# A DLRM tower with a three-layer CIN: half of the adding tree done by accumulating DMAs, small matmuls spread over the quad

## The chip, the cores and the metric

One core of one Trainium2 chip. The metric is the device time of the whole kernel in microseconds, median of several runs. Beside the times there is one profiled execution, from which all rows below come.

## The reference, cut to what matters

```
e = stack([tbl_f[ids[:, f]] for f in range(39)], axis=1)     # (1024, 39, 16), tables of 1000 to 125000 rows
# CIN, three layers; x0 = e, width 128 each, batch 1024, D = 16
out0 = einsum('bid,bjd,ijs->bsd', x0, x0,   w0) + b0         # i, j < 39
out1 = einsum('bid,bjd,ijs->bsd', x0, out0, w1) + b1         # i < 39, j < 128
out2 = einsum('bid,bjd,ijs->bsd', x0, out1, w2) + b2
z = concat([sum_d(out1), sum_d(out2)], axis=1)               # (1024, 256)
h = relu(concat([z, dense_ctx]) @ W_top1 + b_top1)           # 512
h = relu(h @ W_top2 + b_top2)                                # 256
y = h @ W_top3                                               # (1024, 1)
```

All in float32.

## The kernel before, in words

A point is a pair (sample, d); there are 1024 x 16 = 16384 of them. A **block** is 128 points (8 samples), a **quad** is 4 blocks (512 points), and there are 32 quads. Eight quads are a segment. In a quad the work of five engines overlaps over neighbouring quads.

*Lookups.* GpSimd gathers the embedding rows of quad q+2 by 11 indirect DMAs (L270), after a small copy of the indices (L282). SyncE stores them to `xt` in DRAM (L202), transposed and twice over, and loads from there `xrow` (L212), `fields` (L216) and the seven tiles of `pairs` (L220), 117 x 512 each.

*Layer 0.* The products x_i x_j are symmetric, so 20 distances k of (i, i+k) do, three distances in a tile: 7 tiles. VectorE multiplies `pairs` by `fields` in place (`product`, L557), and TensorE multiplies by `w0` into `pv` (`layer0`, L302), two rows of the profile per matmul. ScalarE copies the result to `vh` rounded to fp32r (`keep_v`, L454), and VectorE makes the rest `vl` (`split_v`, L563).

*Layer 1, the bulk.* For one block TensorE makes v^T w1 for all 39 fields (`post`): the fields stand in 10 groups of 4 (group 8 has 3), each group fills one PSUM bank of `pt` by three fp32r matmuls of 512 columns (L318, L319, L320: high by high, high by low, low by high). There are 5 banks, used in turn. A field's 128 columns are then scaled per partition by x[point, field] and added up over the fields. ScalarE does the scaling of groups 0 to 3 and 5 to 8 (`scale`, L464), 31 activations per block, into 32 leaves of `m` (leaf 31 holds the bias b1). VectorE scales groups 4 and 9 and adds them onto the leaves of groups 2 and 7 in the same instruction (L574, four per group). Then VectorE adds the leaves by a tree (`add`, L593): 16 leaves onto 16 (128x2048), 8 onto 8, 4 onto 4, 2 onto 2, and the last into `y`. `m` has two halves, used by blocks in turn; ScalarE starts a block when the block before the last is summed.

*Gram.* Layer 2 and both sums over d need only y^T times x on each sample: `xd` is x spread over 8 samples by a mask (`diagonal`, L601), and one matmul of 320 columns per block (`gram`, L328) gives g, copied by ScalarE (`keep_g`, L471). Once per segment layer 2 runs as 39 matmuls of 256 columns (`layer2`, L339), in the first quad of the next segment.

*Order.* All engines follow an order written by hand. TensorE's quad has 40 slots, one per group; four tables say after which slot the other matmuls stand: `L0_AT` (layer-0 tiles of quad q+1), `GRAM_AT` (grams of quad q-1), `TURN_X_AT` (the four transposes of x, L294) and `LAYER2_AT`. ScalarE's copies follow one slot behind. On VectorE the order within a block is the tree of the block before, with the scaling of group 4 in its middle, then products, then the scaling of group 9. GpSimd does nothing but lookups, and waits for `xt` to be stored before it starts those of the next quad.

Of the kernel before, what the change touches and what calls it, by code (L numbers as in the profile page):

```python
# [14 lines left out]
F = 39  # L15
# [5 lines left out]
QBLOCKS = 4  # L21
# [26 lines left out]

LEAVES = 32
STEPS = 5  # L50
# [15 lines left out]
def bass_dlrm_cin_tower(nc, t):  # L66

    with ExitStack() as ctx:
# [87 lines left out]
        dve_scaled = sem("dve_scaled")  # L156
        summed = sem("summed")
# [105 lines left out]
        @block.gpsimd  # L263
        def _(pool):
            pool.wait_ge(idx_ready, 1)

            def lookups(par, rows):

                for n in range(LOOKUPS):
                    nc.gpsimd.indirect_dma_start(  # L270
                        out=looked[:, par, n, :], out_offset=None, in_=t["tables"],
                        in_offset=bass.IndirectOffsetOnAxis(ap=rows[:, n:n + 1], axis=0),
                    ).then_inc(looked_up[par], 16)

            for q in range(2):
                lookups(q, idx[:, q * LOOKUPS:(q + 1) * LOOKUPS])

            with pool.Fori(1, QUADS // 2) as j:
                for par in range(2):
                    q = 2 * j + par  # L280
                    pool.wait_ge(looked_up[par], j * (16 * LOOKUPS))
                    nc.gpsimd.tensor_copy(idx_now[:, par, :], idx[:, bass.ds(q * LOOKUPS, LOOKUPS)]).then_inc(idx_staged, 1)  # L282
                    pool.wait_ge(xt_stored, (q - 1) * STORED)
                    pool.wait_ge(idx_staged, q - 1)
                    pool.sem_inc(lookups_begun, 1)
                    lookups(par, idx_now[:, par, :])
# [252 lines left out]
        def _(dve):  # L539
# [38 lines left out]
            def add(q, c, step, first=False):  # L578

                b, half = q * QBLOCKS + c, LEAVES >> (step + 1)  # L580
                mm = m[:, c % 2, :, :]
                if step == 0:
                    dve.wait_ge(act_scaled, (b + 1) * NA + RING)
                    dve.wait_ge(dve_scaled, (b + 1) * ND + 1)
                else:
                    dve.wait_ge(summed, (b + 2) * STEPS + step)
                if step < STEPS - 1:
                    out, a, e = mm[:, 0:half, :], mm[:, 0:half, :], mm[:, half:2 * half, :]
# [126 lines left out]
```

## Time and profile before

| | us |
|---|---|
| median of 3 runs | 1406.49 (1403.73 to 1408.94) |
| profiled execution, its own time | 1408.65 |
| its span | 1406.5 |

| engine | busy, us | share | instructions |
|---|---|---|---|
| PE (TensorE, matmul) | 1296.5 | 92% | 5072 |
| ACT (ScalarE) | 1146.9 | 82% | 4186 |
| DVE (VectorE) | 1099.8 | 78% | 1957 |
| POOL (GpSimd) | 472.5 | 34% | 386 |

The granted TensorE clock is at 0.996 of full speed over the span. The DMA engines move 57 GB/s in the mean. Times in a row of the timeline are in microseconds from the start of the span. An instruction on TensorE overlaps the next, so costs there are read from start to start.

### The profile page before, as it was taken

How to read it: one execution, taken by the hardware profiler on the slowest of the kernel's cores; microseconds unless marked ns; L12 is line 12 of the kernel's file. 1: busy time of each engine (PE TensorE's matmuls, PEld its weight loads, DVE VectorE, ACT ScalarE, POOL GpSimd, SP SyncE). 2: the span in 40 equal slices, each digit the busy share in tenths (PEclk: the TensorE clock that was granted, in tenths of full speed). 3: DMA queues.
4: the chain of work that ended last, by engine and by line, in shares of the span. 5: the costliest groups of instructions: out<-in, count | busy, mean ns of one | idle time of the engine just before them, and what ended most of it. 6: DMA issues, size and time to landing. Idle time of an engine off the chain costs nothing.

```text
span 1406.5 us, 22673 instructions
## 1 busy us (share of the span) xinstructions
PE 1296.5 (92%) x5072; PEld 929.0 (66%) x5072; DVE 1099.8 (78%) x1957; ACT 1146.9 (82%) x4186; POOL 472.5 (34%) x386
## 2 busy tenths in 40 slices
PE   1899999999999999999999999999999999999898
PEld 0566666766676666666686666666677666666653
DVE  3588988888768888888858888898867898888810
ACT  1699888988778988889858889999868999898912
POOL 7775433333432333444421444443313440000000
PEclk9999999999999999999999999999999999999999
DMA  5632222222112222222112222212221211211000
GB/s 172 160 81 53 57 56 63 64 64 64 41 28 62 64 64 63 53 56 52 49 47 63 55 56 53 53 50 57 61 63 38 52 51 55 59 57 33 1 1 0
DMA packets 60217, 79.86 MB, mean 57 GB/s; under 512 B 12859, under 2 KB 25936, under 8 KB 60156
## 3 DMA queue, kind: packets, MB, share of 16 engines
q1 hardware_dynamic: 46504, 72.91, 18.0%
q0 software_dynamic: 11264, 2.70, 2.4%
q10 hardware_dynamic: 2388, 3.60, 0.8%
q8 instruction: 20, 0.33, 0.1%
q14 instruction: 41, 0.34, 0.1%
HBM read 74.00 MB, written 5.12 MB: 56 GB/s over the span
## 4 chain that ended last, share of the span: by engine, by line
PE 59%; ACT 23%; DVE 8%; issue 7%; POOL 1%; DMA 1%; ACTq 0%; SPq 0%; DVEq 0%
ACT m L464 21%; PE pv L302 12%; PE pt L318 11%; PE pt L320 11%; PE pt L319 11%; PE px L339 5%; PE pg L328 5%; DVE m L593 5%; DVE m L574 3%; ACT g L471 1%; PE px L294 1%; PE pt L415 1%; POOL looked L270 1%; PE pt L351 1%; PE pt L353 1%
## 5 line engine op out<-in xcount | busy, mean ns | idle before, releaser
L464 ACT ACTIVATE m<-pt,x 128x128 f32<-128x128 f32 x3968 | 1085.6, 477 | 163.5 <-PE pt L320 154.4
L318 PE MATMUL pt<-w1h,vh 128*128 128x512 f32 (+1 forms) x1280 | 631.0, 493 | 34.0 <-DVE m L574 32.1
L270 POOL DMA_INDIRECT looked<-tables_dram,idx_now x330 | 432.3, 1310 | 674.3 <-DMA xt_dram<-looked 579.5
L593 DVE TENSOR_TENSOR m<-m 128x2048 f32<-128x2048 f32 (+3 forms) x512 | 591.7, 1156 | 13.2
L320 PE MATMUL pt<-w1h,vl 128*128 128x512 f32 (+1 forms) x1280 | 499.6, 390 | 0.0
L319 PE MATMUL pt<-w1l,vh 128*128 128x512 f32 (+1 forms) x1280 | 499.0, 390 | 0.0
L574 DVE SCALAR_TENSOR_TENSOR m<-pt,x,m 128x128 f32<-128x128 f32 x1024 | 287.5, 344 | 182.5 <-PE pt L320 180.7
L318 PEld LDWEIGHTS pt<-w1h,vh 128*128 128x128 f32 x1280 | 241.0, 188 | 151.7 <-issue 56.7
L319 PEld LDWEIGHTS pt<-w1l,vh 128*128 128x128 f32 x1280 | 242.2, 189 | 99.7 <-issue 52.2
L320 PEld LDWEIGHTS pt<-w1h,vl 128*128 128x128 f32 x1280 | 240.9, 188 | 51.6
L302 PE MATMUL pv<-pairs,w 117*128 117x512 f32 x448 | 231.1, 599 | 4.7 <-DVE pairs L557 4.7
L557 DVE TENSOR_TENSOR pairs<-pairs,fields 117x512 f32<-117x512 f32 x224 | 145.7, 685 | 7.3 <-DMA pairs<-xt_dram 7.3
L328 PE MATMUL pg<-xd,y 128*128 128x320 f32 x256 | 96.2, 457 | 40.1 <-ACT g L471 28.2
L302 PEld LDWEIGHTS pv<-pairs,w 117*128 117x128 f32 x448 | 84.9, 192 | 23.4 <-DVE pairs L557 5.9
L328 PEld LDWEIGHTS pg<-xd,y 128*128 128x128 f32 x256 | 43.3, 189 | 70.1 <-ACT g L471 24.3
L339 PE MATMUL px<-g,w 128*128 128x256 f32 x312 | 76.2, 388 | 0.6 <-ACT g L471 0.6
L471 ACT ACTIVATE g<-pg 128x320 f32 (+1 forms) x128 | 70.4, 550 | 3.5 <-PE pg L328 3.5
L339 PEld LDWEIGHTS px<-g,w 128*128 128x128 f32 x312 | 60.6, 195 | 11.7 <-issue 1.5
L601 DVE TENSOR_TENSOR xd<-x,mask 128x1280 f32<-128x1280 f32 x32 | 47.5, 1485 | 0.0
L593 DVE TENSOR_TENSOR y<-m 128x128 f32<-128x128 f32 x128 | 37.4, 292 | 9.6
L294 PE MATMUL px<-ident,xrow 39*128 39x39 f32 x128 | 14.3, 238 | 25.4 <-DMA xrow<-xt_dram 25.4
L454 ACT ACTIVATE vh<-pv,b 128x512 fp32r<-128x512 f32 x32 | 25.3, 791 | 13.6 <-PE pv L302 13.6
(38 smaller groups left out, 169.6 us busy)
## 6 DMA issues: line engine op xcount, KB each, us to landing
pairs<-xt_dram SPq DMA_DIRECT2D x224, 234.0 KB
fields<-xt_dram SPq DMA_DIRECT2D x32, 234.0 KB
looked<-tables_dram,idx_now POOLq DMA_INDIRECT x330
xt_dram<-looked SPq DMA_DIRECT2D x64, 53.6 KB
xrow<-xt_dram SPq DMA_DIRECT2D x32, 78.0 KB
xt_dram<-looked SPq DMA_DIRECT2D x32, 48.8 KB
pairs<-wt_dram SPq DMA_DIRECT2D x2, 512.0 KB, 4.8
w<-w_dram ACTq DMA_DIRECT2D x1, 409.5 KB
```

What stands on the lines that cost most here:

```text
L270: nc.gpsimd.indirect_dma_start(out=looked[:, par, n, :], out_offset=None, in_=t["tables"], in_offset=bass.IndirectOffsetOnAxis(ap=rows[:, ...
L302: pe.matmul(pv[:, :], w0[:, tile, :], pairs[0:ROWS, tile, :], start=(tile == 0), stop=(tile == TILES - 1)).then_inc(pairs_used, 1)
L318: pe.matmul(out, vh[:, par, pts], w1h[:, cols], start=True, stop=False)
L319: pe.matmul(out, vh[:, par, pts], w1l[:, cols], start=False, stop=False)
L320: pe.matmul(out, vl[:, par, pts], w1h[:, cols], start=False, stop=True).then_inc(t_ready, 1)
L328: pe.matmul(pg[:, 0:FX * BLOCK_SAMPLES], y[:, c, :], xd[:, c, :, :].rearrange("p i b -> p (i b)"), start=True, stop=True).then_inc(g_made, 1)
L339: mm = pe.matmul(pz, w2[:, i, :], g[:, i, :], start=(i == 0), stop=(i == F - 1))
L464: ins = nc.scalar.activation(m[:, c % 2, leaf(i), :], pt[:, n % BANKS, k * S:(k + 1) * S], ACT.Copy, scale=x[:, par, c, i:i + 1])
L471: nc.scalar.activation(g[:, :, bass.ds(k * QSAMPLES + c * BLOCK_SAMPLES, BLOCK_SAMPLES)], pg[:, 0:FX * BLOCK_SAMPLES].rearrange("p (i b) - ...
L557: nc.vector.tensor_tensor(pairs[0:ROWS, tile, :], pairs[0:ROWS, tile, :], fields[:, par, :], ALU.mult).then_inc(pairs_ready, 1)
L574: ins = nc.vector.scalar_tensor_tensor(mm, pt[:, n % BANKS, k * S:(k + 1) * S], x[:, par, c, i:i + 1], mm, ALU.mult, ALU.add)
L593: nc.vector.tensor_tensor(out, a, e, ALU.add).then_inc(summed, 1)
```

## The change

The adding tree is cut. Its first step (16 leaves onto 16) is gone from VectorE. In its place GpSimd issues two DMAs per block that copy within SBUF and add onto what is there (`accum_op=ALU.add`): `add_low`, leaves 8 to 15 onto 0 to 7, as soon as groups 0 to 4 are scaled, and `add_high`, leaves 24 to 31 onto 16 to 23, when the whole block is scaled. VectorE then adds 16 to 23 onto 0 to 7 and goes on with 4, 2 and 1 leaves: four steps.

GpSimd's program becomes a row of quads: the copy of the indices, then in each block two lookups, `add_low`, one lookup, `add_high`. For this the lookups run one quad further ahead (q+3).

VectorE's order in a block is new: products or the diagonal, scaling of group 4, the additions of the block before, scaling of group 9.

TensorE's tables are new: tiles of layer 0 every five slots from slot 1 to 31, grams after slots 3, 8, 13 and 18, the transposes after slot 5, layer 2 by two matmuls after each of slots 20 to 39.

```diff
-STEPS = 5
+STEPS = 4
-L0_AT = {14: 0, 16: 1, 18: 2, 20: 3, 22: 4, 24: 5, 28: 6}
-GRAM_AT = {2: 0, 5: 1, 8: 2, 12: 3}
-TURN_X_AT = 10
-LAYER2_AT = {15 + 2 * n: range(3 * n, 3 * n + 3) for n in range(F // 3)}
+L0_AT = {1 + 5 * n: n for n in range(TILES)}
+GRAM_AT = {3: 0, 8: 1, 13: 2, 18: 3}
+TURN_X_AT = 5
+LAYER2_AT = {20 + n: range(2 * n, min(2 * n + 2, F)) for n in range(20)}
...
+            def add_low(q, c):
+                b = q * QBLOCKS + c
+                pool.wait_ge(act_scaled, b * NA + ACT_GROUPS.index(3) + 1 + RING)
+                pool.wait_ge(dve_scaled, b * ND + 1 + 1)
+                pool.sem_inc(additions_begun, 1)
+                pool.dma_start(m[:, c % 2, 0:8, :], m[:, c % 2, 8:16, :], accum_op=ALU.add).then_inc(low_added[c], 16)
+
+            def add_high(q, c):
+                b = q * QBLOCKS + c
+                pool.wait_ge(act_scaled, (b + 1) * NA + RING)
+                pool.wait_ge(dve_scaled, (b + 1) * ND + 1)
+                pool.sem_inc(additions_begun, 1)
+                pool.dma_start(m[:, c % 2, 16:24, :], m[:, c % 2, 24:32, :], accum_op=ALU.add).then_inc(high_added[c], 16)
+
+            def quad(q, par, before, looks=True):
+                n = 0
+                if looks:
+                    stage(q + 3, 1 - par, before)
+                for c in range(QBLOCKS):
+                    for add, count in ((add_low, 2), (add_high, 1)):
+                        if looks:
+                            for _ in range(min(count, LOOKUPS - n)):
+                                lookup(1 - par, idx_now[:, 1 - par, :], n)
+                                n += 1
+                        add(q, c)
...
             def add(q, c, step, first=False):
-                b, half = q * QBLOCKS + c, LEAVES >> (step + 1)
+                b, n = q * QBLOCKS + c, 8 >> step
                 mm = m[:, c % 2, :, :]
                 if step == 0:
-                    dve.wait_ge(act_scaled, (b + 1) * NA + RING)
-                    dve.wait_ge(dve_scaled, (b + 1) * ND + 1)
+                    dve.wait_ge(low_added[c], (q + 1) * 16)
+                    dve.wait_ge(high_added[c], (q + 1) * 16)
...
+                other = mm[:, 16:24, :] if step == 0 else mm[:, n:2 * n, :]
+                out = mm[:, 0:n, :]
...
-                nc.vector.tensor_tensor(out, a, e, ALU.add).then_inc(summed, 1)
+                nc.vector.tensor_tensor(out, mm[:, 0:n, :], other, ALU.add).then_inc(summed, 1)
...
                 for c in range(QBLOCKS):
-                    if sums:
-                        add(*before, 0)
-                    if c == 3 and ahead > 0:
-                        split_v(q + 1, 1 - par)
-                    if sums:
-                        add(*before, 1)
-                        add(*before, 2)
-                    scale(q, par, c, 4)
-                    if sums:
-                        add(*before, 3)
-                        add(*before, 4, first)
-                    if c < 3 and ahead > 0:
+                    if c < 2 and ahead > 0:
                         product(q + 1, 1 - par, 2 * c + 2)
-                        if c < 2:
-                            product(q + 1, 1 - par, 2 * c + 3)
+                        product(q + 1, 1 - par, 2 * c + 3)
+                    if c == 1 and ahead > 0:
+                        product(q + 1, 1 - par, 6)
                     if c == 2:
                         diagonal(q, par, n == 0)
                     if c == 3 and ahead > 1:
                         product(q + 2, par, 0)
+                    scale(q, par, c, 4)
+                    if c == 3 and ahead > 0:
+                        split_v(q + 1, 1 - par)
+                    if c > 0 or n > 0:
+                        for step in range(STEPS):
+                            add(*before, step, n == 0 or (n == 1 and c == 0))
+                    if c == 3 and ahead > 1:
                         product(q + 2, par, 1)
                     scale(q, par, c, 9)
```

What this makes of the order on three engines. First VectorE, from the scaling of group 9 in block 1 to that in block 2 of the second quad. Before:

```order
L574 SCALAR_TENSOR_TENSOR m<-pt,x,m 128x128 x3
L593 TENSOR_TENSOR m<-m 128x2048 [waits dve_scaled,act_scaled]
L593 TENSOR_TENSOR m<-m 128x1024 [waits summed]
L593 TENSOR_TENSOR m<-m 128x512 [waits summed]
L574 SCALAR_TENSOR_TENSOR m<-pt,x,m 128x128 [waits t_ready,act_scaled,x_ready]
L574 SCALAR_TENSOR_TENSOR m<-pt,x,m 128x128 x3
L593 TENSOR_TENSOR m<-m 128x256 [waits summed]
L593 TENSOR_TENSOR y<-m 128x128 [waits g_made,summed]
L557 TENSOR_TENSOR pairs<-pairs,fields 117x512 [waits pairs_in6,fields_in]
L601 TENSOR_TENSOR xd<-x,mask 128x1280 [waits g_made,x_ready]
L574 SCALAR_TENSOR_TENSOR m<-pt,x,m 128x128 [waits t_ready,act_scaled,x_ready]
```

The same stretch of the change:

```order
L616 SCALAR_TENSOR_TENSOR m<-pt,x,m 128x128 x3
L643 TENSOR_TENSOR xd<-x,mask 128x1280 [waits g_made,x_ready]
L616 SCALAR_TENSOR_TENSOR m<-pt,x,m 128x128 [waits t_ready,act_scaled,x_ready]
L616 SCALAR_TENSOR_TENSOR m<-pt,x,m 128x128 x3
L635 TENSOR_TENSOR m<-m 128x1024 [waits high_added1,low_added1]
L635 TENSOR_TENSOR m<-m 128x512 [waits summed]
L635 TENSOR_TENSOR m<-m 128x256 [waits summed]
L635 TENSOR_TENSOR y<-m 128x128 [waits g_made,summed]
L616 SCALAR_TENSOR_TENSOR m<-pt,x,m 128x128 [waits t_ready,act_scaled,x_ready]
```

The additions have moved behind the scaling of group 4, stand in one piece, and the first of them waits for two DMAs; the last row, the scaling of group 9, stands right behind them.

GpSimd, half of the body of its loop. Before (one of the two quads in the body):

```order
L282 ISA [waits looked_up0]
L282 COPY idx_now<-idx 117x11
L283 ISA
L270 DMA looked<-tables_dram,idx_now 117x16 [waits xt_stored,idx_staged]
L270 DMA looked<-tables_dram,idx_now 117x16 x10
```

In the change, the first block of a quad and the start of the second:

```order
L281 ISA
L272 DMA looked<-tables_dram,idx_now 117x16 [waits xt_stored,idx_staged]
L272 DMA looked<-tables_dram,idx_now 117x16
L288 ISA
L289 ISA [waits act_scaled]
L291 DMA m<-m 128x1024 [waits dve_scaled]
L272 DMA looked<-tables_dram,idx_now 117x16
L296 ISA
L297 ISA [waits act_scaled]
L299 DMA m<-m 128x1024 [waits dve_scaled]
L272 DMA looked<-tables_dram,idx_now 117x16 x2
```

Every DMA of the additions waits for ScalarE and VectorE, and lookups stand between them.

TensorE, slots 30 to 32 of a quad, where block 3 begins. Before:

```order
L318 MATMUL pt<-w1h,vh 128x512
L319 MATMUL pt<-w1l,vh 128x512
L320 MATMUL pt<-w1h,vl 128x512
L318 MATMUL pt<-w1h,vh 128x512
L319 MATMUL pt<-w1l,vh 128x512
L320 MATMUL pt<-w1h,vl 128x512
L318 MATMUL pt<-w1h,vh 128x512
L319 MATMUL pt<-w1l,vh 128x512
L320 MATMUL pt<-w1h,vl 128x512
```

In the change:

```order
L360 MATMUL pt<-w1h,vh 128x512
L361 MATMUL pt<-w1l,vh 128x512
L362 MATMUL pt<-w1h,vl 128x512
L344 MATMUL pv<-pairs,w 128x512
L360 MATMUL pt<-w1h,vh 128x512
L361 MATMUL pt<-w1l,vh 128x512
L362 MATMUL pt<-w1h,vl 128x512
```

The last layer-0 tile now stands in block 3 (`layer0` is L344 of the change, the groups L360 to L362).

## Rows read from the trace of the kernel before

**Rows 1.** The page, part 1: busy us, share, instructions.

```profile
PE 1296.5 (92%) x5072; PEld 929.0 (66%) x5072; DVE 1099.8 (78%) x1957; ACT 1146.9 (82%) x4186; POOL 472.5 (34%) x386
```

**Rows 2.** Timeline of PE, three sets of transposes: start us, us, instruction.

```profile
615.33 0.44 PE L294 MATMUL px<-ident,xrow 39*128 39x39 f32 x4
...
693.45 0.43 PE L294 MATMUL px<-ident,xrow 39*128 39x39 f32 x4
...
747.86 0.44 PE L294 MATMUL px<-ident,xrow 39*128 39x39 f32 x4
```

**Rows 3.** Chain of waits, shares by line, 596 to 616 and 618 to 634.

```profile
by line: ACT m L464 62.9%; issue 10.3%; PE pg L328 8.1%; PE pt L318 5.6%; PE pt L320 3.6%; PE pt L319 3.5%; ACT g L471 3.4%; PE px L294 1.9%; ACT vh L454 1.2%; ACTq L471 0.6%; ACTq L181 0.2%; ACTq L462 0.2%
...
by line: PE pv L302 35.0%; PE pt L319 22.6%; PE pt L320 22.6%; PE pt L318 22.5%
```

**Rows 4.** Timeline of PE, single matmuls; in brackets idle time before and releaser.

```profile
603.58 0.50 PE L318 MATMUL pt<-w1h,vh 128*128 128x512 f32 x1 [0.95 <-DVE m L574]
...
606.34 0.40 PE L320 MATMUL pt<-w1h,vl 128*128 128x512 f32 x1
...
607.35 0.39 PE L319 MATMUL pt<-w1l,vh 128*128 128x512 f32 x1
...
607.81 0.39 PE L318 MATMUL pt<-w1h,vh 128*128 128x512 f32 x1
...
608.52 0.39 PE L318 MATMUL pt<-w1h,vh 128*128 128x512 f32 x1
...
618.91 0.39 PE L320 MATMUL pt<-w1h,vl 128*128 128x512 f32 x1
...
620.24 0.39 PE L319 MATMUL pt<-w1l,vh 128*128 128x512 f32 x1
```

**Rows 5.** Timeline of ACT, blocks 3 and 0.

```profile
597.36 12.39 ACT L464 ACTIVATE m<-pt,x 128x128 f32<-128x128 f32 x47
609.39 0.69 ACT L471 ACTIVATE g<-pg 128x320 f32 x1
```

**Rows 6.** Groups of DVE by form: count, busy us, mean ns, idle before.

```profile
L593 DVE TENSOR_TENSOR m<-m 128x2048 f32<-128x2048 f32 x128 | 293.4, 2292 | 5.5
L574 DVE SCALAR_TENSOR_TENSOR m<-pt,x,m 128x128 f32<-128x128 f32 x1024 | 287.5, 344 | 182.5 <-PE pt L320 180.7 <-ACT m L464 1.8
...
L593 DVE TENSOR_TENSOR m<-m 128x1024 f32<-128x1024 f32 x128 | 156.5, 1223 | 3.3
L557 DVE TENSOR_TENSOR pairs<-pairs,fields 117x512 f32<-117x512 f32 x224 | 145.7, 685 | 7.3 <-DMA pairs<-xt_dram 7.3
...
L593 DVE TENSOR_TENSOR m<-m 128x512 f32<-128x512 f32 x128 | 88.6, 692 | 4.4
...
L593 DVE TENSOR_TENSOR m<-m 128x256 f32<-128x256 f32 x128 | 53.3, 416 | 0.0
...
L593 DVE TENSOR_TENSOR y<-m 128x128 f32<-128x128 f32 x128 | 37.4, 292 | 9.6
```

**Rows 7.** Timeline of POOL, two lookups.

```profile
607.25 2.36 POOL L270 DMA_INDIRECT looked<-tables_dram,idx_now  x1 [0.30 <-issue]
609.92 0.99 POOL L270 DMA_INDIRECT looked<-tables_dram,idx_now  x1 [0.30 <-issue]
```

**Rows 8.** Timeline of POOL and of SP: a last lookup, and SyncE's next store.

```profile
37.10 0.99 POOL L270 DMA_INDIRECT looked<-tables_dram,idx  x1 [0.30 <-issue]
...
39.50 1.18 SPq L202 DMA_DIRECT2D xt_dram<-looked  x3
```

**Rows 9.** DMA view: queue by share, then issues with KB and us to landing.

```profile
q1 hardware_dynamic: 46504, 72.91, 18.0%
...
pairs<-wt_dram SPq DMA_DIRECT2D x2, 512.0 KB, 4.8
...
b<-b_dram ACTq DMA_DIRECT2D x2, 0.5 KB, 3.5
```

**Rows 10.** Timeline of DVE beside rows 7.

```profile
606.46 4.28 DVE L593 TENSOR_TENSOR m<-m 128x2048 f32<-128x2048 f32 x3
```

More of the change, by code:

```diff
@@ L156, in bass_dlrm_cin_tower @@
         dve_scaled = sem("dve_scaled")
+        additions_begun = sem("additions_begun")
+        low_added = [sem(f"low_added{c}") for c in range(QBLOCKS)]
+        high_added = [sem(f"high_added{c}") for c in range(QBLOCKS)]
         summed = sem("summed")
@@ L264, in _, with lookup, stage @@
         def _(pool):
+            def lookup(par, rows, n):
+                nc.gpsimd.indirect_dma_start(
+                    out=looked[:, par, n, :], out_offset=None, in_=t["tables"],
+                    in_offset=bass.IndirectOffsetOnAxis(ap=rows[:, n:n + 1], axis=0),
+                ).then_inc(looked_up[par], 16)
+            def stage(q, par, before):
+                pool.wait_ge(looked_up[par], before * (16 * LOOKUPS))
+                nc.gpsimd.tensor_copy(idx_now[:, par, :], idx[:, bass.ds(q * LOOKUPS, LOOKUPS)]).then_inc(idx_staged, 1)
+                pool.wait_ge(xt_stored, (q - 1) * STORED)
+                pool.wait_ge(idx_staged, q - 1)
+                pool.sem_inc(lookups_begun, 1)
@@ L265, in _ @@
             pool.wait_ge(idx_ready, 1)
-            def lookups(par, rows):
+            for par in range(2):
                 for n in range(LOOKUPS):
[L270 to L286, printed above, removed]
+                    lookup(par, idx[:, par * LOOKUPS:(par + 1) * LOOKUPS], n)
@@ L288, in _ @@
+            stage(2, 0, 1)
+            for n in range(LOOKUPS):
+                lookup(0, idx_now[:, 0, :], n)
+            pool.wait_ge(consts_in, 16 * 6)
+            quad(0, 0, 1)
+            with pool.Fori(0, (QUADS - 4) // 2) as j:
+                quad(2 * j + 1, 1, j + 2)
+                quad(2 * j + 2, 0, j + 2)
+            quad(QUADS - 3, 1, 0, looks=False)
+            quad(QUADS - 2, 0, 0, looks=False)
+            quad(QUADS - 1, 1, 0, looks=False)
         @block.tensor
```

8 lines of the change are left out of this document (2 added, 6 removed).

## The prediction

> **What bounds the kernel now.** I read the busy shares first [rows 1]: TensorE (PE) is at 92%, but ScalarE (82%) and VectorE (78%) are close enough that each can hold it in places. So the next view is one period of the loop. The transposes of x mark the quads [rows 2]: 615.33 to 693.45 is two plain quads, 39.06 us each; the next interval, 54.41 us, is a quad that also carries layer 2. There are 27 plain intervals and 3 of the second kind between the first transpose of the loop and the last; with the first and the last quad they are all 32.
>
> Then the chain of waits, cut at two stretches of one quad [rows 3]. From 596 to 616 (block 3 and block 0 of the next quad) ScalarE's scaling holds 62.9% of it, and gram matmuls another 8.1%. From 618 to 634 (blocks 1 and 2) it is PE alone, line by line, with 35.0% for layer 0. The reader is to see that the bound changes sides within a quad. The reason is in the costs of the pieces. On PE [rows 4] one group of three 512-wide matmuls takes 0.71 us (607.81 to 608.52), so I count 0.705; the 384-wide one three quarters, 0.53. A layer-0 tile between two groups: 618.91 to 620.24 is 1.33, less the 0.47 that two of three steps take anyway: 0.86. A gram by the same count: 606.34 to 607.35, 1.01 less 0.47: 0.54. The four transposes 0.44 [rows 2]. ScalarE starts one 128x128 scaling every 0.256 us (47 of them from 597.36 to 609.39) [rows 5], and has 31 per block: 7.9 us.
>
> PE's own work in a block is therefore 9 x 0.705 + 0.53 = 6.9 us and what is laid between. Before: block 0 has 3 grams, 8.5; block 1 a gram, the transposes and 3 tiles, 10.5; block 2 has 4 tiles, 10.3; block 3 nothing, 6.9. Sum 36.2 (36.1 before rounding), while the quad takes 39.06. **The missing 2.9 us per quad** lie where PE has least of its own work: in block 3 and block 0 it runs ahead of ScalarE (7.9 us and the copies of v and g), fills its ring of banks and waits. One of the waits ends with VectorE instead: 0.95 us at 603.58 [rows 4], since the long additions stand ahead of the scaling of a group.
>
> **The spreading** moves nothing between engines: still 7 tiles, 4 grams, 1 set of transposes. Block 0 now has 2 tiles, 2 grams and the transposes, 10.1; block 1 has 2 and 2, 9.7; block 2 has 2 tiles, 8.6; block 3 one tile, 7.8. ScalarE's 7.9 us fits under three of them; in block 3, with the copy of v, it is some 0.6 us late, and four banks of 0.7 us cover that. If nothing else holds, the quad falls to PE's 36.1. Layer 2 goes from 13 sets of three to 20 sets of two: more changes between kinds of matmul, fewer waits in the first half. I count these 3 quads as unchanged.
>
> **The additions** [rows 6]. VectorE had per block 2.29 + 1.22 + 0.69 + 0.42 + 0.29 = 4.9 us. The first goes (293.4 us in all), the other four stay: 2.62 and gaps, 2.7. The 16-leaf step and the bottom half are done by two accumulating DMAs of 8 leaves each, 128 x 4 KB = 512 KB. So VectorE is freed by 9.2 us a quad, which takes away the 0.95 us wait; a freer VectorE is not worth more by itself.
>
> What is new is **a closed loop**. GpSimd's second DMA of a block waits for VectorE's scaling of group 9; VectorE's additions wait for its landing; and group 9 of the next block stands behind these additions in VectorE's order. Call L the time from that scaling's end to the start of the additions. One turn is L + 2.7 + 1.12 (four scalings, 287.5 us / 256). In block 3 one product of 0.65 (145.7 / 224) stands in it too. Per quad: 4L + 15.9. Behind the waiting DMA on GpSimd stand only lookups, which have a quad of time to spare; behind the waiting additions stands group 9, for whose bank PE's group 4 of the next block waits. The loop is as fast as PE at L = 5.05 and eats the whole gain at L = 5.8 (15.9 + 23.2 = 39.1).
>
> **L is not in the trace of before**; its parts are bounded thus. Issue by GpSimd: 0.99 us, an undisturbed lookup [rows 7]. From there to the release of a waiting engine: the last lookup ends at 38.09, SyncE goes on at 39.50 [rows 8], 1.4. The bytes: a 512 KB load took 4.8 from issue to landing and a 0.5 KB one 3.5 [rows 9], so one pass over 512 KB is 1.3. An accumulation has to read its destination as well, two passes, 2.6. With 0.1 for the wake-up, L = 5.1. Low end: one pass, 3.8. High end: three passes that do not overlap, at the mean rate of the SyncE queue: 18.0% of 16 x 1406.5 us for 72.91 MB is 18 GB/s per engine, 1.82 us for its 32.8 KB; 5.5 in all, L = 8.0. I take the middle since all three parts have near rows and only the second pass is argued.
>
> The Trainium skill has a price for the second pass (Collectives: The Full Stack, Part 3, why link rate is missed): reduce-scatter runs at half the rate of all-gather, 31 against 62 GB/s on two engines, because an add needs two source reads, not because the adder is slow. By that estimate the bytes cost 2.1 us, L = 4.6, and the loop would lie under PE's 36.1. No run here shows it.
>
> **Sum.** At L = 5.1 the loop takes 36.3 us, PE 36.1. The two are a tie, and loads of pairs share the DMA engines with the additions, so I add 0.3: 36.6. Saved: 2.46 x 27 = 66 us. First quad: tile 0 is asked for at slot 1 and the first addition stands behind 13 lookups, so I count no gain there. The last quad has no tiles and no transposes; there the loop (4 x 8.9) is a little longer than ScalarE's work: 1 us lost. The end is hidden by the hidden layer. 1408.65 - 66 + 1 = 1343.6 on the profiled execution's own time; that time is 2 us over the median, so I say **1343 us**.
>
> **Rivals.**
> (a) The gain is partly eaten, L from 5.3 to 5.7: 37.1 to 38.7 a quad, 1357 to 1400. For it: collisions with 2 KB packets of the loads; the SyncE queue alone keeps the 16 engines busy for 18.0% of the span [rows 9], and does so in bursts.
> (b) The loop is closed too tightly: the second of the two DMAs lands late in every block, L over 5.8, and the kernel is **slower**. At L = 6.2 the quad is 40.7, 1408.65 + 44 = 1453; at the high end of 8.0 it is 47.9, near 1660. For it: no row shows an accumulating DMA at all. Against it: the DMAs come in whole 4 KB rows per partition, and the two of a block are issued about half a block, 4.5 us, apart, so they hardly overlap.
> (c) The issue on GpSimd is held by VectorE. Lookups show it: the one at 607.25 took 2.36 us, not 0.99, and ended 0.86 after the 2.29 us addition that started at 606.46 [rows 7, 10]. Right behind the scaling of group 9 VectorE has a product or the diagonal in every block. If the accumulating DMA is held like a lookup, 4 x 0.65 us go into the loop: 36.3 + 2.6 = 38.9, 1404, no change.
> The Trainium skill (SBUF — State Buffer, Who interferes with whom) says that a VectorE instruction with two SBUF inputs contends with a GpSimd instruction that reads SBUF, not with one that only writes it. The trace agrees for lookups, which read their indices. The new DMAs read no indices, so by that rule (c) does not happen.
> (d) PE is not freed though the loop fits: ScalarE then waits for its buffer of m in place of VectorE's scalings, and plain quads stay near 39. 1400 to 1420.
>
> **Chances.** Forecast (1325 to 1357) 0.48; (a) 0.17; (c) 0.08; (b) 0.20; (d) 0.07. A measurement of this kernel tells about 0.5% from no change, that is 7 us. Faster: 0.48 + 0.17 = 0.65. Same: (c) and part of (d), 0.11. Slower: (b) and the rest, 0.24. The range reaches from PE's floor (1408.65 - 78 = 1330, and a little for a cheaper first quad) to L = 6.2: 1325 to 1450. Below it I leave 0.03, above it 0.15. The sure parts alone (forecast and (a)) span 1325 to 1400.
>
> **What would show each step.** Transposes of x 36 to 37 us apart: spreading and loop as said. A chain of waits with PE lines in all four blocks, and layer 0 in each. The group 128x2048 of VectorE gone, four sizes left. The accumulating DMA in the list of issues with about 4 to 4.5 us to landing (L less the wake-up and what of GpSimd's time lies before its start). If VectorE's additions mostly wait for that DMA and group 9 comes right behind them, the loop decides; if they wait for it and PE still has no gap, the loop is hidden. I am wrong if the second DMA needs over 5.8 us, or if GpSimd is late with it because of lookups, which the waits of GpSimd and the spacing of its issues would show.

## Result and profile after

| | before | changed |
|---|---|---|
| median, us | 1406.5 (1403.7 to 1409.0) | **1393.1** (1389.6 to 1397.1) |
| ratio | 1 | 0.9905, interval 0.9883 to 0.9927 |
| span of the profiled execution | 1406.5 | 1392.1 |

The kernel is 13.4 us faster, a little under 1%. 65 had been forecast. First the page of the changed kernel: part 1, two DMA queues of part 3, the chain by line of part 4, groups of part 5, one issue of part 6.

```profile
PE 1307.0 (94%) x5072; PEld 927.4 (67%) x5072; DVE 823.5 (59%) x1829; ACT 1131.4 (81%) x4186; POOL 638.3 (46%) x642
...
q0 software_dynamic: 48128, 136.93, 53.6%
q1 hardware_dynamic: 46504, 72.91, 17.0%
...
DMA m<-m 26%; DVE m L635 13%; ACT m L506 11%; PE pt L360 7%; PE pt L362 6%; PE pt L361 6%; PE px L381 5%; PE pv L344 4%; DVE m L616 2%; PE pg L370 2%; DVE y L635 1%; POOL looked L272 1%; PE pt L457 1%; ACT vh L496 1%; PE pt L393 1%
...
L635 DVE TENSOR_TENSOR m<-m 128x1024 f32<-128x1024 f32 (+2 forms) x384 | 299.9, 781 | 252.7 <-DMA m<-m 243.9
...
L616 DVE SCALAR_TENSOR_TENSOR m<-pt,x,m 128x128 f32<-128x128 f32 x1024 | 288.0, 344 | 206.9 <-PE pt L362 120.4
...
m<-m POOLq DMA_DIRECT2D x256, 512.0 KB, 5.2
```

VectorE is freed as planned (78% in [rows 1], now 59%; the 128x2048 additions of [rows 6] are gone), yet a quarter of the chain is now the accumulating DMA, and VectorE's additions stand idle 243.9 us for it. The DMA queue of GpSimd keeps the engines busy for half the span. The transposes of x, as in [rows 2]:

```profile
613.03 0.44 PE L336 MATMUL px<-ident,xrow 39*128 39x39 f32 x4
...
651.05 0.44 PE L336 MATMUL px<-ident,xrow 39*128 39x39 f32 x4
```

A plain quad takes 38.0 us here, where 36.6 was forecast and 39.06 was measured before. One turn of the loop in it, from VectorE's timeline and GpSimd's:

```profile
610.26 1.12 DVE L616 SCALAR_TENSOR_TENSOR m<-pt,x,m 128x128 f32<-128x128 f32 x4
611.30 1.28 DVE L599 TENSOR_TENSOR pairs<-pairs,fields 117x512 f32<-117x512 f32 x2
613.20 1.13 DVE L616 SCALAR_TENSOR_TENSOR m<-pt,x,m 128x128 f32<-128x128 f32 x4 [0.61 <-PE pt L362]
616.73 1.23 DVE L635 TENSOR_TENSOR m<-m 128x1024 f32<-128x1024 f32 x1 [2.41 <-DMA m<-m]
```

```profile
611.99 0.87 POOL L299 DMA_DIRECT2D m<-m  x1 [4.58 <-DVE m L616]
```

The scaling of group 9 ends at 611.38. GpSimd, idle for 4.58 us and waiting for just that, starts to issue at 611.99: 0.61 us. The additions start at 616.73, so L = 5.35. L is, as in the prediction, the time from the end of that scaling to the start of the additions. The four of this quad are 5.35, 6.13, 5.25 and 5.17; their sum is 21.9, and 21.9 + 15.9 = 37.8. Over 105 turns between 180 and 1230 us the median L is 5.46 (wake-up 0.61, issue 0.91, the start of the issue to the additions 4.84), the mean 5.73. In most turns the profile names ScalarE (L506) and not VectorE as what released this DMA. But ScalarE's last scaling of the block ended 1.6 to 4.7 us before the issue, differently in each turn, while the scaling of group 9 ended about 0.6 us before it in 99 of the 100 turns of plain quads. So it is VectorE that the DMA waits for, as the loop says.

The line of the second DMA says what of L is the DMA:

```profile
L299 POOL DMA_DIRECT2D m<-m x128: 836/907/976, 60.3 to 1324.1; - x128
...
DMA to landing us min/median/max: 4.3/4.5/7.7
```

The second place is the start. These two stretches hold the same 434 matmuls on TensorE, up to quad 3, before and after (columns: us, busy per engine with counts, granted clock, DMA share, GB/s):

```profile
40.00:160.00 120.00, 110.28 (x434) 79.97 (x434) 98.00 (x177) 104.18 (x387) 75.11 (x63) 0.99 0.38 99
```

```profile
40.00:174.00 134.00, 117.84 (x434) 83.83 (x435) 72.46 (x162) 102.27 (x381) 70.10 (x70) 0.91 0.77 173
```

14 us more for the same work, at twice the DMA share. The granted clock is at 0.91 in place of 0.99: TensorE runs part of it at the lower of its two levels (1.2 and 2.4 GHz) after it has stood idle, and the matmuls there last 0.63 us in place of 0.40. One such place, from TensorE's timeline; from 74 to 78 us the granted clock is 0.50:

```profile
73.87 0.80 PE L360 MATMUL pt<-w1h,vh 128*128 128x512 f32 x1 [3.22 <-DVE m L616]
74.46 0.63 PE L361 MATMUL pt<-w1l,vh 128*128 128x512 f32 x1
```

So the waits cost twice. Of the 14 us TensorE is idle 6.4 longer (16.2 against 9.7), and busy 7.6 longer with the same matmuls.

Where each kernel spends its time, from the last matmul of the first group of each quad (us). "Plain" is the mean of the 25 plain quads from 3 on; all kernels but the first two are experiments below.

| | quads 0, 1, 2 | quad 3 starts | plain quad | with layer 2 | quad 31 starts |
|---|---|---|---|---|---|
| before | 39.5, 39.2, 38.8 | 159.9 | 39.06 | 54.5 | 1299.8 |
| changed | 49.4, 43.7, 39.5 | 173.6 | 37.89 | 53.9 | 1282.5 |
| e1, spreading alone | 45.9, 37.8, 37.8 | 162.7 | 37.80 | 53.0 | 1266.7 |
| e2, DMAs alone | 46.8, 44.8, 39.5 | 173.3 | 39.57 | 55.9 | 1330.5 |
| e3, lower half alone | 43.6, 36.4, 36.3 | 157.2 | 36.24 | 53.1 | 1222.7 |
| e5, copies | 47.8, 36.1, 36.1 | 162.2 | 36.08 | 53.3 | 1224.3 |
| e6, small loads | 45.5, 37.5, 38.1 | 164.7 | 37.00 | 53.9 | 1251.3 |
| e8, both late | 54.0, 49.1, 50.8 | 196.3 | 48.91 | 61.0 | 1602.0 |
| e12, half size | 44.4, 37.2, 36.3 | 160.1 | 36.24 | 53.1 | 1225.5 |

Against before the changed kernel loses 13.7 us up to quad 3, wins 31.0 from there to quad 31, and loses 3.0 at the end: 14.3, the difference of the spans.

### The profile page after: what moved, and what is told of

It is laid out like the page before. It is cut to its first block, busy times and chain, and to the rows that moved or that the text cites. A ratio compares the mean times of both kernels' runs of the same rounds, so it can differ in the third digit from the quotient of the medians.

```text
span 1392.1 us, 23289 instructions
## 1 busy us (share of the span) xinstructions
PE 1307.0 (94%) x5072; PEld 927.4 (67%) x5072; DVE 823.5 (59%) x1829; ACT 1131.4 (81%) x4186; POOL 638.3 (46%) x642
## 3 DMA queue, kind: packets, MB, share of 16 engines
q0 software_dynamic: 48128, 136.93, 53.6%
## 4 chain that ended last, share of the span: by engine, by line
PE 33%; DMA 26%; DVE 17%; ACT 12%; issue 8%; POOL 1%; DVEq 0%; ACTq 0%; SPq 0%; POOLq 0%
DMA m<-m 26%; DVE m L635 13%; ACT m L506 11%; PE pt L360 7%; PE pt L362 6%; PE pt L361 6%; PE px L381 5%; PE pv L344 4%; DVE m L616 2%; PE pg L370 2%; DVE y L635 1%; POOL looked L272 1%; PE pt L457 1%; ACT vh L496 1%; PE pt L393 1%
## 5 line engine op out<-in xcount | busy, mean ns | idle before, releaser
L506 ACT ACTIVATE m<-pt,x 128x128 f32<-128x128 f32 x3968 | 1069.6, 464 | 167.1 <-DVE y L635 92.3
L360 PE MATMUL pt<-w1h,vh 128*128 128x512 f32 (+1 forms) x1280 | 639.1, 499 | 37.9 <-DVE m L616 20.2
L362 PE MATMUL pt<-w1h,vl 128*128 128x512 f32 (+1 forms) x1280 | 501.1, 391 | 0.0
L635 DVE TENSOR_TENSOR m<-m 128x1024 f32<-128x1024 f32 (+2 forms) x384 | 299.9, 781 | 252.7 <-DMA m<-m 243.9
L272 POOL DMA_INDIRECT looked<-tables_dram,idx_now x330 | 363.5, 1101 | 125.9 <-issue 125.6
L360 PEld LDWEIGHTS pt<-w1h,vh 128*128 128x128 f32 x1280 | 242.2, 189 | 187.2 <-ACT m L506 61.7
L299 POOL DMA_DIRECT2D m<-m x128 | 114.6, 895 | 473.1 <-ACT m L506 282.6
L361 PEld LDWEIGHTS pt<-w1l,vh 128*128 128x128 f32 x1280 | 243.5, 190 | 91.2 <-issue 50.8
L362 PEld LDWEIGHTS pt<-w1h,vl 128*128 128x128 f32 x1280 | 242.2, 189 | 52.4
L344 PE MATMUL pv<-pairs,w 117*128 117x512 f32 x448 | 233.3, 604 | 11.1 <-DVE pairs L599 11.1
L291 POOL DMA_DIRECT2D m<-m x128 | 126.2, 986 | 76.8 <-DVE m L616 53.9
L344 PEld LDWEIGHTS pv<-pairs,w 117*128 117x128 f32 x448 | 86.4, 193 | 35.2 <-issue 10.4
L370 PE MATMUL pg<-xd,y 128*128 128x320 f32 x256 | 90.3, 434 | 1.9 <-ACT g L513 1.9
L513 ACT ACTIVATE g<-pg 128x320 f32 (+1 forms) x128 | 76.8, 600 | 2.9 <-PE pg L370 2.9
L370 PEld LDWEIGHTS pg<-xd,y 128*128 128x128 f32 x256 | 47.3, 190 | 9.7 <-issue 4.1
L635 DVE TENSOR_TENSOR y<-m 128x128 f32<-128x128 f32 x128 | 37.4, 292 | 10.9 <-DVE m L635 0.2
## 6 DMA issues: line engine op xcount, KB each, us to landing
xt_dram<-looked SPq DMA_DIRECT2D x64, 53.6 KB
```

What stands on the lines that cost most here:

```text
L272: nc.gpsimd.indirect_dma_start(out=looked[:, par, n, :], out_offset=None, in_=t["tables"], in_offset=bass.IndirectOffsetOnAxis(ap=rows[:, ...
L291: pool.dma_start(m[:, c % 2, 0:8, :], m[:, c % 2, 8:16, :], accum_op=ALU.add).then_inc(low_added[c], 16)
L344: pe.matmul(pv[:, :], w0[:, tile, :], pairs[0:ROWS, tile, :], start=(tile == 0), stop=(tile == TILES - 1)).then_inc(pairs_used, 1)
L360: pe.matmul(out, vh[:, par, pts], w1h[:, cols], start=True, stop=False)
L361: pe.matmul(out, vh[:, par, pts], w1l[:, cols], start=False, stop=False)
L362: pe.matmul(out, vl[:, par, pts], w1h[:, cols], start=False, stop=True).then_inc(t_ready, 1)
```

## Experiments

Theory: the loop (scaling of group 9, second DMA, additions) sets the plain quad, 4L + 15.9, and L is longer than forecast; the start is a loss of its own. Rivals: TensorE or ScalarE holds the quad anyway; the additions by DMA are innocent and the spreading disappoints.

### Each part alone: e1, e2, e3

e1 is the kernel before with the four new tables. e2 is the change with the four old ones. e3 keeps only the first DMA of a block; VectorE adds the upper 8 leaves itself:

```diff
-                    for add, count in ((add_low, 2), (add_high, 1)):
+                    for add, count in ((add_low, 3),):
...
+                    nc.vector.tensor_tensor(mm[:, 16:24, :], mm[:, 16:24, :], mm[:, 24:32, :], ALU.add).then_inc(summed, 1)
```

> The kernel before with nothing but the four new tables (tiles, grams, transposes, layer 2); VectorE does the whole tree as before. Theory A (the loop through the accumulating DMA is what holds the changed kernel's plain quad at 37.9 us): without it the quad falls to what PE needs or to VectorE's own work (34.1 us busy in a quad of 39.0 before), so 36.1 to 37.2 us per plain quad; the first quad still loses some 7 us to tile 0 being asked for at slot 1. 1355 to 1370 us, faster than the change. Rival B (VectorE is relieved by the change and that is what made the 1.1 us per quad; spreading alone gives nothing, since the long additions keep standing ahead of the scaling of groups 4 and 9): plain quad near 39, 1405 to 1415 us.

> The changed kernel with the four tables of before: the additions by DMA alone, no spreading. Theory A: tiles clump in blocks 1 and 2 (10.5 and 10.3 us of PE), and in blocks 3 and 0 the loop takes 5.4 + 3.8 (+ 0.65) = 9.2 to 9.9 us instead of ScalarE's 8 to 10, so the quad is 39 to 40 us, and the start still loses to the late first additions: 1405 to 1425 us, no gain or slower. Rival B (freeing VectorE is what pays): plain quad 38, about 1393 us.

> The changed kernel with only the low half added by DMA (leaves 8 to 15 onto 0 to 7, issued half a block earlier); VectorE adds leaves 24 to 31 onto 16 to 23 itself (one more 128x1024 addition, 1.22 us) and no longer waits for a DMA that starts after the scaling of group 9. The result is complete. Theory A (loop): the loop is open, plain quads fall to PE's 36.1 to 36.3 us; the first quads lose less as well: 1335 to 1350 us. Rival C (the DMAs themselves disturb, by traffic on the 16 engines or in SBUF, or ScalarE waits for its buffer whatever the half): plain quads stay at 37 to 38, 1375 to 1395 us.

| | no DMA | lower half | both halves |
|---|---|---|---|
| old tables | 1406.5 | | 1445.2 (e2), 1.0273 [1.0248, 1.0299] |
| new tables | 1373.6 (e1), 0.9763 [0.9739, 0.9787] | **1332.4** (e3), 0.946 [0.9432, 0.9489] | 1393.1 (change) |

The tables are worth 33 us without DMAs and 52 with them. The two DMAs together **cost** 20 us over e1. Beside the new tables the first DMA is worth 41 us, and the second takes 61 away. The 41 are not the DMA's alone: with it came VectorE's new order and lookups one quad further ahead, and no run has these without a DMA.

e1 and e2 both came out longer than the ranges expected for them. e2 is 20 us over the upper end; 13 of its 34 us over before are the first three quads, and its plain quads are in the range. e1 is 3.6 us over, and its plain quad is 37.8, where 36.1 to 37.2 had been expected. It is as long as the full change's, but for another reason. Its waits (us in total, times, longest):

```profile
DVE m L574 <- PE pt L320: 110.6, 72, 4.6
...
PEld pt L318 <- DVE m L574: 52.5, 31, 1.8
...
PE pt L318 <- DVE m L574: 42.3, 30, 1.5
```

There TensorE waits for VectorE, whose long tree stands ahead of a scaling: 42.3 us in all, about the 1.6 us by which each of 25 plain quads is longer than e3's. The change removed that wait and put the DMA loop in its place at the same height. In e3 neither is left; TensorE is busy without a gap (columns as above):

```profile
160.00:1200.00 1040.00, 1039.84 (x4222) 774.40 (x4221) 822.83 (x1670) 962.37 (x3559) 490.32 (x419) 1.00 0.52 113
```

Yet e3's DMA takes as long to land as the 5.2 us on the changed kernel's page:

```profile
DMA to landing us min/median/max: 4.4/5.2/8.3
```

It is issued half a block ahead of its use, and so its length costs nothing: VectorE waited for it once in the whole run, 0.5 us.

### What L is made of: e5, e6

e5 makes both DMAs plain copies, so the sums of half of the leaves are left out. The edit of the first; the second is the same:

```diff
-pool.dma_start(m[:, c % 2, 0:8, :], m[:, c % 2, 8:16, :], accum_op=ALU.add)
+pool.dma_start(m[:, c % 2, 0:8, :], m[:, c % 2, 8:16, :])
```

> The change with its 256 DMAs as plain copies: same order, same waits, same 512 KB, but nothing is added by them, so the tree's sums are those of half of the leaves. It tests whether the time to landing comes from the second read of an accumulation. Theory (the loop decides, quad = 4L + 15.9, and a packet of 4 KB takes 328 ns when it adds and some 160 ns when it copies): 8 packets per DMA engine fall from 2.6 to 1.3 us, L from 5.5 to 4.2, the loop to 32.7 us, below TensorE's 36.1. Plain quads 36.1 to 36.3, so 27 x 1.7 = 46 us less: 1345 to 1355 us. Rival (the time to landing is a fixed cost of issue and notice, or the loop decides nothing): plain quads stay at 37.9, 1385 to 1395 us.

1329.4 us, 0.9457 [0.9428, 0.9486]. Plain quads 36.08: TensorE's floor, as expected. The kernel came out below the expected range, which had counted these quads alone (46 us): the first three quads won 11.4 us of what the change had lost there, and the last stretch 6. The queue and the issue in e5's page:

```profile
q0 software_dynamic: 48128, 136.93, 29.5%
...
L299 POOL DMA_DIRECT2D m<-m x128 | 73.6, 575 | 384.9 <-DVE m L616 241.3
...
m<-m POOLq DMA_DIRECT2D x256, 512.0 KB, 3.0
```

Same packets, same bytes, but 29.5% of 16 x 1327.7 us for 53.6% of 16 x 1392.1. The difference, 5670 us over 32768 packets of 4 KB, is 0.17 us each. Read singly, such a packet takes 328 ns when it adds and 159 when it copies (medians). With 8 packets per engine that is 1.4 us per DMA. GpSimd's issue of the second DMA is shorter too, 0.58 for 0.90. The issue lies within the time to landing, which falls from 4.5 to 3.0 us for the second DMA.

e6 cuts the loads of `fields` and `pairs` in the loop to 64 of 512 columns; later products use stale values.

```diff
-sp.dma_start(pairs[0:ROWS, tile, :], rows_of(q, tile * DT, 1))
+sp.dma_start(pairs[0:ROWS, tile, 0:n], rows_of(q, tile * DT, 1, n))   # n = 64 in the loop
```

> The change with the loads of fields and pairs inside the loop cut to 64 of 512 columns (the products for later quads use stale values in the rest). It tests collisions between these loads and the accumulating DMAs. Theory: collisions cost 0.5 to 1 us of L (5.5 in the change, about 5.0 undisturbed), so plain quads 36.1 to 36.9 and 1355 to 1375 us. Rival (lookups, stores and the accumulations themselves set L, not the loads): plain quads stay at 37.6 to 37.9, 1385 to 1393 us.

1361.9 us, 0.968 [0.9649, 0.971]. The queue of the loads and the issue:

```profile
q1 hardware_dynamic: 46504, 22.59, 6.5%
...
m<-m POOLq DMA_DIRECT2D x256, 512.0 KB, 4.6
```

L falls to 5.19 in the median, and 4 x 5.19 + 15.9 = 36.7; the quads' median is 36.9. So collisions with these loads are 0.27 us of L and 1 us of a quad. They are real, but the smaller part of what L is too long by.

### The loop itself, lengthened and shortened: e8, e12

e8 issues the first DMA only when the whole block is scaled, right ahead of the second. The lookups of the block stand ahead of both.

```diff
             def add_low(q, c):
-                pool.wait_ge(act_scaled, b * NA + ACT_GROUPS.index(3) + 1 + RING)
-                pool.wait_ge(dve_scaled, b * ND + 1 + 1)
+                pool.wait_ge(act_scaled, (b + 1) * NA + RING)
+                pool.wait_ge(dve_scaled, (b + 1) * ND + 1)
...
-                    for add, count in ((add_low, 2), (add_high, 1)):
+                    for add, count in ((add_low, 3), (add_high, 0)):
```

> The change with the lower half's DMA issued only right before the upper half's, after the whole block is scaled. It doubles what hangs on the end of a block. Theory (the loop decides, quad = 4L + 15.9): one more issue of 0.9 us and up to 2.6 us more of bytes on the same DMA engines, L = 5.5 + 2.6 to 3.5 = 8.1 to 9.0, plain quads 48 to 52 us, kernel 1680 to 1790 us. Rival (TensorE or ScalarE holds the quad and the loop is only near it): a rise of the quad well below 4 x 2.6, to 39 to 44 us, kernel 1430 to 1570 us.

1730.3 us, 1.2304 [1.226, 1.2347]: as the theory has it. Plain quads 48.9; the median L is 8.71, which gives 50.7, within 4%. In e8 the DMA takes nearly half of the page's chain, and TensorE nearly nothing:

```profile
DMA m<-m 47%; DVE m L635 16%; DVE m L616 6%; PE px L381 4%; POOL m L291 4%; PE pt L360 2%; PE pt L361 2%; PE pt L362 2%; PE pv L344 1%; PE pt L457 1%; POOL looked L272 1%; PE pg L370 0%; DVE y L635 0%; DVEq L612 0%; ACT m L506 0%
```

e12 halves the bytes at the end of the loop:

```diff
-pool.dma_start(m[:, c % 2, 16:24, :], m[:, c % 2, 24:32, :], accum_op=ALU.add)
+pool.dma_start(m[:, c % 2, 20:24, :], m[:, c % 2, 28:32, :], accum_op=ALU.add)
...
+nc.vector.tensor_tensor(mm[:, 16:20, :], mm[:, 16:20, :], mm[:, 24:28, :], ALU.add).then_inc(summed, 1)
```

> The full change with the second DMA of a block halved: leaves 28 to 31 onto 20 to 23 by DMA (256 KB), 24 to 27 onto 16 to 19 by VectorE (0.7 us, while it waits for the DMA anyway). It changes one size, the bytes at the end of the loop. Theory (packets of 328 ns, 4 of them in place of 8 on each DMA engine): L falls by 1.3 us from 5.5 to 4.2, 4L + 15.9 = 32.7, under TensorE's 36.1: plain quads 36.1 to 36.5, 1345 to 1352 us. Rival (a fixed cost of issue and notice sets L): plain quads 37.5 to 38, 1383 to 1393 us.

1336.0 us, 0.9503 [0.9468, 0.9539], plain quads 36.05 in the median; the start won 13.5 us beside them, hence the time 9 us below the range expected. The second DMA's line:

```profile
DMA to landing us min/median/max: 3.1/4.0/6.9
```

The shortest landing falls from 4.3 to 3.1: 1.2 us for four packets fewer per engine, at 328 ns 1.3. The median falls by 0.5 only, since this DMA now comes nearer behind the first. VectorE waits 54.4 us for it in the whole run, in place of 243.9. A calculated L has no meaning here, since VectorE mostly waits for TensorE.

### The start: e4, e7, e9, e10, e11, e13, e14, e15

In the change TensorE waits first for the product of tile 0, asked for at slot 1 before `pairs` has landed; then for VectorE's scaling, held by additions whose DMAs land late:

```profile
48.97 2.05 PE L344 MATMUL pv<-pairs,w 117*128 117x512 f32 x2 [6.82 <-DVE pairs L599]
```

```profile
70.04 2.41 DVE L635 TENSOR_TENSOR m<-m 128x1024 f32<-128x1024 f32 x3 [5.98 <-DMA m<-m]
```

Three things could be at fault: the tiles' slots (A), GpSimd's first addition behind 13 lookups (B), and the 2.5 MB load of w2 that SyncE issues at about 51 us (C). The edits:

```diff
A  +FIRST_L0_AT = {9: 0, 13: 1, 17: 2, 20: 3, 24: 4, 28: 5, 31: 6}      # first quad only
   +late = n == 0 and c == 0      # products 2 and 3 behind the scaling of group 4 there
B  -for n in range(LOOKUPS):
   +for n in range(9):
        lookup(0, idx_now[:, 0, :], n)
   +add_low(0, 0)                 # and two lookups after it
C  -sp.dma_start(w2[:], ...)
   +sp.dma_start(w2[:, rows, :], ...)      # 6 pieces, after the loads of quads 2 to 7
```

e4 is the change with tiles at the old slots in the first quad, and w2 whole but two quads later. e7 is e3 with A, e9 is e3 with A and B, e11 is e9 with w2 whole but two quads later, e15 is e9 with C. On the full change, e10 is A and B, e14 is C, e13 all three.

> The changed kernel with two edits of its start: the 2.5 MB load of w2 and three small loads are issued after the second quad instead of ahead of it, and in the first quad alone the layer-0 tiles stand where they stood before (slots 14 to 28). The result is complete. The first three quads take 132.5 us in the changed kernel, 117.5 before. If the late tile 0 (6.8 us) and DMAs that share the engines with the w2 load (9.5 us to landing in place of 4.5) are the cause, the three take 118 to 122 us and the time is 1378 to 1384 us, with plain quads unchanged at 37.9. If it is GpSimd, whose lookups stand ahead of the first additions, only the 6.8 us come back at most: 1386 to 1390 us.

> The lower half by DMA alone, with another order in the first quad only: TensorE's layer-0 tiles at slots 9, 13, 17, 20, 24, 28 and 31, and VectorE's products 2 and 3 behind the scaling of group 4 in block 0. Theory (TensorE waits at slot 1 for a product whose pairs have not landed, then runs at its lower clock): block 0 of the first quad falls from 18.6 us to 11 or 12, the quad from 43.6 to 36.5 to 38; 1324 to 1328 us. Rival (the first quad is held by the loads wherever the tiles stand): stays at 42 to 44, 1332 us.

> The lower half by DMA with the first quad's order of e7_low_first, and on GpSimd the first addition issued after 9 of the 11 lookups of quad 2 in place of after 13 lookups; the lookups of quad 3 follow. Theory (what moved to block 2 of the first quad in e7_low_first is GpSimd's backlog: its first addition was issued at 60.74 us and landed at 68.10, while its leaves were scaled at 51.3): block 2 of the first quad falls from 18.9 to 9 to 11 us, the quad from 46.4 to 37 to 39, and the kernel to 1323 to 1327 us. Rival (the load of w2 with its 2.5 MB holds the additions of that time wherever they are issued): the first quad stays over 43 us, 1330 to 1335 us.

> The full change with the same two corrections in the first quad (tiles of layer 0 from slot 9 on, products behind the scaling of group 4 in block 0; GpSimd's first addition after 9 lookups). Theory (the change lost 14 us before quad 3, and its steady quads are set by the loop): plain quads stay at 37.9, the first two quads fall from 49.4 and 43.7 to about 40 each, 1377 to 1384 us. Rival (the loads of w2 hold it): under 4 us gained, 1389 to 1394 us.

> e9_low_pool_first with the loads of w2 and the biases issued two quads later, when no lookups pile up. Theory (a large load costs only where an addition is waited for, and with the lower half by DMA alone nothing waits closely): 0 to 3 us less than e9_low_pool_first, the stall not coming back in quad 2 as it did in e4_start. Rival (the load stalls whichever quad it falls in): quad 2 at 43 to 45 us and no gain.

> e10_full_first with the load of w2 cut into 6 pieces of 0.4 MB, one after the loads of each of quads 2 to 7 (layer 2 first needs it in quad 8). Theory (the load of w2 holds the accumulating DMAs of the first quads, 9 to 12 us to landing in place of 5): quad 3 starts at 160 to 163 us in place of 171.1, pieces add 0 to 3 us later on, kernel 1380 to 1386 us. Rival (the additions and lookups of the start are in each other's way without w2 too): quad 3 starts after 168 us, kernel over 1388 us.

> The change with only the load of w2 cut into those 6 pieces; tiles and GpSimd's order as in the change. Theory (the load is one of two causes; the tile at slot 1 still makes TensorE wait 6 to 7 us in block 0): quad 3 starts at 165 to 168 us in place of 173.6, kernel 1385 to 1389 us. Rival (the load is nothing): 173 us and 1391 to 1395 us.

> e9_low_pool_first with the load of w2 in those 6 pieces. With nothing waiting closely the steady quads stay at 36.2; the first quad falls from 42.7 to 37 to 41 us: quad 3 starts at 152 to 157 us in place of 158.0, kernel 1325 to 1329 us. Rival: 1330 to 1333 us, no gain.

| | quads 0, 1, 2 | quad 3 starts | kernel, us | ratio |
|---|---|---|---|---|
| e4 | 44.3, 39.0, 45.9 | 171.8 | 1396.0 | 0.9911 [0.9882, 0.9939] |
| e10, A B | 49.0, 42.4, 39.3 | 171.1 | 1391.1 | 0.9888 [0.9866, 0.991] |
| e14, C | 47.5, 38.9, 38.5 | 166.4 | 1393.2 | 0.9906 [0.9882, 0.993] |
| e13, A B C | 43.6, 39.1, 39.5 | 162.8 | 1390.5 | 0.9881 [0.9848, 0.9913] |
| e7, lower half, A | 46.4, 36.3, 36.3 | 161.3 | 1333.6 | 0.9478 [0.9451, 0.9505] |
| e9, lower half, A B | 42.7, 37.4, 36.3 | 158.0 | 1330.2 | 0.9449 [0.9432, 0.9466] |
| e11, w2 two quads later | 41.2, 36.1, 36.3 | 155.0 | 1329.6 | 0.9439 [0.9412, 0.9466] |
| e15, lower half, A B C | 39.8, 36.5, 36.3 | 154.0 | **1328.1** | 0.9436 [0.9421, 0.9452] |

Of the two single causes C is the larger: 7.2 us of the changed kernel's first three quads, against 2.5 for A and B; all together 10.8 of the 13.7. The load acts on the DMAs of the additions. The same first addition, issued at 52.3 us in e9 beside the load, and at 51.6 in e11 without it:

```profile
m<-m POOLq DMA_DIRECT2D x1, 512.0 KB, 12.3
```

```profile
m<-m POOLq DMA_DIRECT2D x1, 512.0 KB, 5.0
```

The load is not alone in it. It stood whole and in its old place in e5 and e6, and still 11.4 of the 13.7 us came back when the additions were plain copies, and 8.9 when the loads of `fields` and `pairs` were small. The load of w2, the loads of quads and the additions meet on the DMA engines at the start, and any one of them made lighter or moved won much of the loss back.

A alone only moved the loss: in e7 block 0 of the first quad fell from 18.6 to 11.3 us, and block 2 rose from 8.6 to 18.9, where the first addition, issued at 60.74 behind the lookups, landed at 68.10. My theories expected more than that from A (e7) and from A and B (e9, e10); they fail there, since they left the load out. In e9 block 2 of the first quad did fall, but the quad took 42.7 us where 37 to 39 had been expected, and the kernel was 3 us over its range. The theory of e4 fails too: its first three quads took 129.2 us, not 118 to 122. In e4 the whole load, moved two quads on, took the stall with it: quad 2 has 45.9 us, the two additions issued beside it took 10.3 in the median. In e11 the same move costs nothing, since nothing waits closely for the first half.

But the time of the full change hardly follows. Quad 3 started where it was expected to in e13 and e14, and yet both kernels are over the times expected, e13 by 4.5 us and e14 by 4.2; their ratios overlap the change's. In e13 the pieces of w2 slow the loop where they fall, quads 3 to 5 taking 38.8 us each against 38.0 in e10, and its last stretch, from quad 31 on, was 112.3 us against 109.4. These last stretches differ by several us between kernels with the same code there (115.6 in e3, 107.7 in e7), so a profile can't settle 3 us of the total. What is shown is that most of the loss of the first three quads (10.8 of 13.7 us) has these causes, not that a kernel of both halves can be had much below 1390.

## Why the prediction was wrong

**What bounds the kernel before, and the floor.** Right. The floor of 36.1 appears wherever the loop is out of the way: 36.08 in e5, 36.05 in e12's median, 36.24 in e3, and the blocks of e5 are 10.2, 9.6, 8.6 and 7.7, as forecast to 0.1.

**The spreading.** Right only together with the relief of VectorE. The prediction held that "a freer VectorE is not worth more by itself" than one wait of 0.95 us. With the new tables and VectorE's old work (e1) plain quads stayed at 37.8, 1.6 us above e3's. It is no part of the miss, since the change did free VectorE.

**The closed loop.** Right as a mechanism, and as a formula to within 2 us: 4L + 15.9 gives 37.7, 36.7 and 50.7 with the median L of the change, e6 and e8, where plain quads took 37.9, 36.9 (median) and 48.9.

**The step that failed first is the size of L.** The prediction put 5.1 and called loop and floor a tie, with 0.3 for collisions. Measured: 5.46. Term by term: issue 0.99, measured 0.91. Release 1.4 and two passes of 2.6, 4.99 with the issue: measured 4.5 to landing and 4.84 to the start of the additions. The second pass, argued from no row, is there: 328 ns a packet against 159, and 8 x 328 ns = 2.6 us, as put. "With 0.1 for the wake-up": 0.61. That one small term is 4 x 0.5 = 2 us of a quad; the collisions, met by 0.3 of a quad, are 1 us (e6). Against them stand the shorter terms. Of 2.46 us per plain quad 1.17 came. Over the 25 plain quads from 3 on this is 61.5 forecast and 29 measured.

The Trainium skill (Collectives: The Full Stack, Part 3, Why 7× under link rate) has reduce-scatter, which adds, run at half the rate of all-gather, which copies, because an add needs two source reads. If that holds here too, a packet that adds takes twice as long; the runs agree, 328 to 159 ns. The time worked out from the page's rate, 2.1 us for the bytes and a loop under the floor, did not come: 8 packets of 328 ns are 2.6 us, and the wake-up and the collisions were missing from that estimate too.

**The step that failed second is "First quad: ... I count no gain there".** It was counted as no loss either, and the two quads behind it as full winners. Forecast for the first three quads: 4.9 us won; measured: 13.7 lost. The prediction had looked at lookups ahead of the first addition and at tile 0, but not at the load of w2, which stood in the trace of before. A load that was hidden while nothing waited for DMA came to be on the path once the adding tree was made of DMAs.

**Last quad.** 1 us lost was forecast; 3.0 measured, within what this stretch scatters. The forecast itself was put together loosely: 1343.6 on the profiled execution's time, less the 2 us named there, is 1341 or 1342, not 1343.

**Rivals.** (a), gain partly eaten, L from 5.3 to 5.7 and 1357 to 1400, is what happened to L; it had 0.17, the forecast 0.48. That the time lies in its range too is in part luck: by the plain quads alone it would be 1377, and the rest is the loss at the start, which (a) does not have. A tie between two bounds should not have been priced at its better side: every error in L above 5.05 costs four times itself, and none below it wins anything. (b), L over 5.8 and slower, did not happen in the change; e2 comes near it, with a mean L of 6.04, plain quads of 39.6 and a kernel 2.7% slower, of which 13 of 34 us are the first three quads. (c), the issue held like a lookup, is false: the second DMAs were issued in 0.84 to 0.98 us whatever VectorE did, as in the turn above, where two products, 1.28 us together, ran from 611.30. The Trainium skill's rule (SBUF — State Buffer, Who interferes with whom), that such an instruction of VectorE contends only with one of GpSimd that reads SBUF, agrees with this if the issue reads nothing there, as the prediction took it. (d), PE not freed though the loop fits, is false: e3, e5 and e12 reach the floor.

**The sum.** 65 us forecast. Less 32 in the plain quads, 19 at the start and 2 at the end, plus 2 in the quads with layer 2, which had been counted as unchanged and won 0.6 each: 14, the difference of the spans.

## What to carry to other kernels

An addition by DMA is cheap where it is issued well ahead of its use, and dear at the end of a chain: half of this tree, with the order that came with it, was worth 41 us, the other half lost 61, with the same instruction. When a new wait closes a loop, count the turns per period, price each link (the wake-up of the issuing engine too), and treat a tie with another bound as a loss. Also look which big loads had been harmless only because nothing waited for a DMA while they ran.

## What the runs showed of the hardware that I had not expected

GpSimd, idle and waiting for a semaphore that VectorE had raised, began to issue its DMA 0.61 us after the scaling's end, in nearly every turn. Between the wait and the DMA stands an increment of another semaphore; how much of the 0.61 is due to it was not tried. An accumulating DMA of 512 KB within SBUF took 4.3 us from issue to landing at best and 4.5 in the median of the second DMAs, a plain one 2.8 and 3.0; a 256 KB accumulating one 3.1 at best. Beside a load of 2.5 MB the accumulating one took 9.4 to 12.3 us (the change, e4, e9), the plain one 8.2 and 9.3 (e5). The issue of a plain copy took GpSimd 0.58 us, that of an accumulating one 0.90 for the second DMA of a block and 0.99 for the first.
